# A graph layer's start: three of ten zero-fills on another queue, and edge attributes loaded two groups ahead

**Trace summary.** One profiled execution on the slowest core, in us unless ns is written; L12 is line 12 of the kernel. 1 busy time (PEld: TensorE's weight loads), 2 busy tenths in 40 slices (PEclk: granted clock), 3 DMA queues, 4 the chain that ended last, 5 costly groups with the idle time before them and its releaser, 6 DMA issues.

```text
span 1605.4 us, 24603 instructions
## 1 busy us (share of the span) xinstructions
PE 1304.5 (81%) x7491; PEld 885.6 (55%) x7491; DVE 938.7 (58%) x2976; ACT 443.3 (28%) x766; POOL 1046.1 (65%) x956
## 2 busy tenths in 40 slices
PE   1008888888888888888887888888999699999996
PEld 1004445445444544555454554455666499999995
DVE  9104455455545545545554554555777478888886
ACT  0001111111111111111111111111222177777776
POOL 8763666666666666666666666664434477888885
PEclk9558899999999999998999999999999899999998
DMA  9994333333333333333333333333333399999996
GB/s 383 404 412 155 92 104 101 103 98 105 101 103 102 98 104 103 98 105 94 106 99 104 102 96 103 104 100 94 112 100 100 128 354 388 383 384 384 380 389 226
DMA packets 156843, 284.94 MB, mean 177 GB/s; under 512 B 28047, under 2 KB 92323, under 8 KB 156709
## 3 DMA queue, kind: packets, MB, share of 16 engines
q1 hardware_dynamic: 110020, 162.78, 31.5%
q10 hardware_dynamic: 21600, 68.32, 10.6%
q0 software_dynamic: 25088, 52.23, 10.6%
HBM read 188.31 MB, written 94.91 MB: 176 GB/s over the span
## 4 chain that ended last, share of the span: by engine, by line
PE 31%; DVE 29%; another core or an unknown queue 28%; issue 8%; SPq 3%; DMA 1%; POOL 0%; ACT 0%; ACTq 0%; POOLq 0%
DVE junk L761 14%; PE psum L549 9%; DVE onehot L753 6%; PE psum L559 6%; PE psum L546 5%; DVE pick L743 4%; DVE xsT L734 3%; PE psum L488 2%; PE psum L502 1%; PE psum L505 1%; PE psum L514 1%; PE psum L530 1%; PE psum L525 1%; PE psum L518 1%
## 5 line engine op out<-in xcount | busy, mean ns | idle before, releaser
L340 POOL DMA_INDIRECT x_src<-x_d,idx_src x392 | 391.8, 999 | 281.6 <-PE psum L476 144.0
L381 POOL DMA_INDIRECT table<-q,pos x392 | 398.5, 1017 | 196.2 <-issue 113.4
L761 DVE CUSTOM_DVE_ANT_0 junk<-onehot,psum 128x625 f16<-128x625 f16 x392 | 299.9, 801 | 69.4 <-PE psum L505 62.7
L776 DVE COPY q<-psum 128x512 f32<-128x512 f32 x98 | 67.8, 692 | 465.2 <-remote 441.5
L502 PE MATMUL psum<-onehot,after 128*128 128x512 f16 (+1 forms) x780 | 180.8, 315 | 159.4 <-DVE rank L761 157.8
L488 PEld LDWEIGHTS psum<-pick,window 128*128 128x128 f32 x1568 | 205.4, 204 | 108.7 <-issue 108.7
L488 PE MATMUL psum<-pick,window 128*128 128x128 f32 x1568 | 202.0, 284 | 46.0 <-issue 46.0
L502 PEld LDWEIGHTS psum<-onehot,after 128*128 128x128 f16 x780 | 54.6, 100 | 286.6 <-issue 272.3
L505 PE MATMUL psum<-onehot,before 128*128 128x512 f16 (+1 forms) x784 | 185.2, 321 | 0.0
L441 POOL TENSOR_TENSOR rstd<-var_eps,minus_half 128x5 f32<-128x5 f32 (+1 forms) x79 | 134.5, 1704 | 71.0 <-DVE var_eps L821 71.0
L590 ACT ACTIVATE hT<-psum,b_e 128x512 f32<-128x512 f32 x98 | 67.3, 687 | 363.7 <-remote 170.3
(11 more groups left out here) (92 smaller groups left out, 1524.9 us busy)
## 6 DMA issues: line engine op xcount, KB each, us to landing
window<-x_d SPq DMA_DIRECT2D x392, 128.0 KB
slots_in<-table SPq DMA_DIRECT2D x79, 528.0 KB, 6.2
table<-empty ACTq DMA_DIRECT2D x9, 4224.0 KB
x_in<-x_d SPq DMA_DIRECT2D x78, 320.0 KB, 4.9
xT_in<-xT_d SPq DMA_DIRECT2D x78, 320.0 KB, 5.2
out<-y_out ACTq DMA_DIRECT2D x78, 320.0 KB, 5.3
place<-place_dram SPq DMA_DIRECT2D x98, 128.0 KB
x_src<-x_d,idx_src POOLq DMA_INDIRECT x392
```

What stands on the lines that cost most here:

```text
L340: pool.indirect_dma_start(rows, None, x[:, :], bass.IndirectOffsetOnAxis(ap=idx[:, g * TILES + t:g * TILES + t + 1], axis=0)).then_inc(don ...
L381: pool.indirect_dma_start(table[:, :], bass.IndirectOffsetOnAxis(ap=pos[:, g * TILES + t:g * TILES + t + 1], axis=0), q[g % Q][:, t, :], None,
L761: V.tensor_tensor_reduce(out=junk[t % 2][:], in0=onehot[g % 2][:, t, :], in1=p_rank[t % 2], scale=-step if t % 2 else step, scalar=0.0, op ...
```

**Old kernel.**

| quantity | value |
|---|---|
| median of 3 runs | 1607.53 us (1601.69 to 1609.44) |
| profiled execution, its own time | 1606.88 us |
| span of its profile | 1605.4 us |
| TensorE busy | 1304.5 us, 81% of the span |
| VectorE busy | 938.7 us, 58% |
| GpSimd busy | 1046.1 us, 65% |
| transfers of the program | 284.94 MB, mean 177 GB/s |
| rate in the first three of 40 slices (0 to 120 us) | 383, 404 and 412 GB/s |
| rate in the middle slices | about 100 GB/s |

**Task.**

```python
edge_input = jnp.concatenate([x[row], x[col], edge_attr], axis=-1)
h = jax.nn.silu(edge_input @ eW1 + eb1)
m_ij = jax.nn.silu(h @ eW2 + eb2)
agg = jax.ops.segment_sum(m_ij, row, num_segments=x.shape[0])
node_input = jnp.concatenate([x, agg], axis=-1)
update = jax.nn.silu(node_input @ nW1 + nb1) @ nW2 + nb2
y = x + update
out = _layernorm(x + y, axis=-1)
```

**Change tried.** SyncE issues the last three of the ten fills, after the weights and the first two attribute tiles; ScalarE issues the other seven. In the loop SyncE loads the attributes of group g + 2 after the windows of that group, where it loaded those of group g before them.

```diff
+ACT_FILLS = 7
...
             sp.dma_start(idx_dst[:], dst_idx).then_inc(s_idx_dst, 16)
 
+            def fill(b, n):
+                sp.dma_start(slot_rows(b, n), empty[:].unsqueeze(1).to_broadcast([P, n, BUCKETS_IN_BLOCK * ROW])
+                             ).then_inc(s_fill, 16)
+
+            def load_attr(g):
+                if g >= GROUPS:
+                    return
+                wait(sp, s_h_mm, g - 1)
+                sp.dma_start(attr[g % 2][:], attrT[:, g * GROUP:(g + 1) * GROUP]).then_inc(s_attr[g % 2], 16)
+
+            for g in range(2):
+                load_attr(g)
+            sp.wait_ge(s_empty, 2)
+            for b, n in FILL_BLOCKS[ACT_FILLS:]:
+                fill(b, n)
             sp.wait_ge(s_place_b, 2)
...
                 for g in range(GROUPS):
-                    load_attr(g)
                     load_windows(g + 2)
+                    load_attr(g + 2)
                     load_place(place_dram[min(g + 3, GROUPS - 1)], g + 3)
...
             act.wait_ge(s_empty, 2)
-            for b, n in FILL_BLOCKS:
+            for b, n in FILL_BLOCKS[:ACT_FILLS]:
```

More of the change, by code:

```diff
@@ L264, in load_place @@
                 sp.dma_start(place[g % 2][:], rows.partition_broadcast(P)).then_inc(s_place[g % 2], 16)
-            def load_attr(g):
-                wait(sp, s_h_mm, g - 1)
-                sp.dma_start(attr[g % 2][:], attrT[:, g * GROUP:(g + 1) * GROUP]).then_inc(s_attr[g % 2], 16)
             def load_windows(g):
```

**Outcome.** New time over old: 1.0108, so slower.

The changed kernel takes 1621.71 us (median of 9 runs, 1618.92 to 1626.61), the kernel before 1604.95 us (median of 10): a ratio of 1.0108, 95% interval 1.0091 to 1.0126. That is some 17 us slower. The profiled execution of the changed kernel took 1616.67 us, 5 us less than its median, so the first two profiles are only 9.8 us apart. TensorE's mean granted clock was higher in both profiles of the changed kernel (0.942 and 0.934) than in both of the kernel before (0.923 and 0.924), so a lower clock does not explain the loss.

The account below looks back on a forecast made before the run. The prediction took the loop's start, held by the first attribute tile while the transfer engines were full with the fill, as the bound. Starting 4 to 5 us earlier gave 1607.5 - 5 = 1602.5 us, range 1592 to 1612 us.

Parts of the forecast that it names:

- in the loop's steady state nothing changes: Main loop: the place load moves later by half a group, still stands a group ahead of its use; no change in time.
- The split's cost: Before the loop: plan's writes and first windows queue behind three fills of 4.2 MB each; windows start at 100 us.
- the sum that gave the loop's start: ScalarE's seven fills end at 118 to 120 us; remaining windows, a place and its landing add about 4: near 123 us.
- the fill's end: Before the loop: transfer engines are full, share 1.03 at 411 GB/s, so splitting does not move the end, about 121 us.
- The strongest way to slower: Before the loop: SyncE's queue gets less than half, its fills end near 118 us; loop starts near 145, kernel 1625 us.
- The attribute tile's wait: Before the loop's first matmul at 127.68 us: idle behind the first attribute tile, at most 33.42 us removed.
- the slow issue: Window issue before the loop: four took 23.80 and 25.19 us while the fill ran, 4.95 us once it was over.

**Why the prediction was wrong.**

It forecast 1602.5 us, 5 us faster, in a range of 1592 to 1612 us. Measured were 1621.71 us, 17 us slower than the 1604.95 us of before.

**What the 17 us are made of.** By kernels that hold one part of the change each, the new order of loads in the loop costs 0.5 to 0.6% (8 to 10 us), and the fills on SyncE's queue cost 0.7 to 0.8% (12 to 13 us). Against that the two early attribute tiles gain 0.25 to 0.35% (4 to 6 us). Split by time it is about 10 us between the first and the last scatter, and the rest ahead of the first scatter. The prediction had the loop at nothing and the head, all that comes before the first scatter, at 4 to 5 us gained. Both terms failed.

**The step that failed first: "in the loop's steady state nothing changes".** The prediction saw that the place load moves half a group later and still stands a group ahead of its use, and took that for free. It checked whether the data come in time, not what the load now coincides with. This is the main cause of the net slowdown, about 10 of the 17 us: from the first to the last scatter the loop takes 1122.9 us instead of 1113.2 us in one pair of profiles on one chip, and 1122.3 instead of 1112.3 us in another pair. The attribute load of group g + 2 waits for the hidden-layer product of group g, the newest, and SyncE works in order, so place and windows wait behind it and all three go out together under GpSimd's gathers. With nothing changed but the attributes loaded one group ahead, so that this wait was always met, the loop took 1111.1 us and the kernel 1.0028 of before, where the changed kernel beside it took 1.0115. With the old loop order put back and the rest of the change kept it took 1.0047, where the changed kernel took 1.0108, and 10 of 70 counted rounds were long instead of 35. A round runs from the first scatter of one group to that of the next, and is called long from 12.3 us on.

Shown is the wait as the cause. How the loads' new time makes a round take 12.5 us instead of 12.0 us is not. It goes with ScalarE's copy of the destination rows: in the changed kernel that copy waits 382.0 us in total with no releaser named, before 221.3 us, and 221.6 us with the attributes one group ahead. The 36 long rounds of the changed kernel are exactly the rounds in which the copy starts 4 us or more after the first scatter. Whether the place or the windows delay it, and by what way, was not tried.

**The split's cost: right path, terms too small.** The prediction had the plan's writes (they hold where the windows start) and with them the first windows wait behind SyncE's three fills, and so they did. It let those fills start at 19 us, move some 180 GB/s and end near 88 us. They moved 12.4 MB in 26.6 to 95.0 us, which is 182 GB/s, so the share of the engines was right and the end 7 us late. From there to the first window it counted 12 us; it was 16.8 us in one execution and 23.7 us in the other, with windows from 111.75 and 119.02 us on, not 100. It let the other seven fills end at 118 to 120 us and the loop start 4 us behind them; they ended at 125.7 and 124.2 us, and the loop started 4.1 and 5.8 us behind them. So of the sum that gave the loop's start the fill's end was the term most off. Already in the kernel before it stood too early: the last packet of the fill ends at 127.6 us there, not at about 121 us.

What makes the split dear shows beside the kernel with all fills on ScalarE and the new attribute loads kept. There the first windows come at 58.59 us, the hidden-layer product of group 0 is done at 107.6 us, under the fill, and group 1 begins at 130.31 us. With the split group 0 begins only when the fill is over, and group 1 at 138.82 and 142.42 us. The first scatter came at 149.4 us against 157.7 and 161.3 us, and the kernel took 1.0024 of before against 1.0108 and 1.0115. The strongest way to slower that the prediction named, SyncE's queue starved and the loop starting at 145 us, did not happen: from 20 to 70 us its queue had 42.4% of the engines beside ScalarE's 50.6%. That its 1625 us lie near the measured time is chance.

**The attribute tile's wait: right that it held the loop's start, wrong that the loop would start earlier without it.** The prediction put the loop's start near 123 us, 4 to 5 us earlier; it was 129.82 us where it had been 127.68 us, and in the later pair 130.05 us where it had been 123.53 us. Taken alone, the two early tiles brought the kernel to 0.9975 of before, 4 us, though the tile had been waited for 33.42 us. Even there ScalarE, busy issuing fills until 103.94 us, was the next thing in the way, and behind it a wait of ScalarE until 121.32 us whose releaser is not known.

**The fill's end.** The prediction said that splitting the fill does not move its end, since the transfer engines are full. The share was 1.03 before and after, at 411 and 414 GB/s. The Trainium skill, "DMA: Bandwidth & Descriptors", section "Issuing engines are not separate DMA queues", says that issuing from several engines saves only the time to issue; the trace agrees, with nothing gained in rate. The end did come 2.0 and 4.4 us earlier in the two pairs. The windows of groups 0 and 1, 1 MB in all, moved under the fill before and move only at its end now; whether that is the reason was not tried.

**What to carry to other kernels.**

A load that is put further ahead into the same two buffers must wait for a newer consumer to free its buffer, and on an engine that issues in order everything behind it inherits that wait. Check for each load behind it when it goes out and what else goes out at that moment, not only whether it still lands in time. And a short transfer whose landing gates a chain doesn't belong behind megabytes in the same queue: here 1.5 KB took 31 us. Three parts with effects of a quarter to nearly one per cent each were hidden in one change; only running them alone told them apart.

**What the runs showed of the hardware that was not expected.**

- SyncE's issue of four windows took 25.27 us from 87.53 us on in the kernel in which SyncE's three fills came only behind the windows of groups 0 and 1, though from 100 to 112 us the transfer engines were busy only 0.25 of the time. A full set of transfer engines is therefore not the whole reason for the slow issue that the prediction read from the kernel before. GpSimd was issuing gathers in that time (8.95 us busy of the 12). Against gathers as the only reason stands the kernel before: its gathers pause at 113.9 us, and from the seventh window's issue (112.7 us) to the eighth's (120.4 us) it still took 7.7 us. The reason stays open.
- With gathers and scatters both in a round the loop takes mostly about 12.0 or 12.5 us; behind the last gather, with scatters alone, it takes 9.1 us a round, and also in the first rounds, with gathers alone. GpSimd's eight issues are about 10.1 us of the round, but VectorE's copy of the messages waits as well. In the kernel before, in the middle and then behind the last gather (timeline of VectorE):

```profile
614.50 0.69 DVE L776 COPY q<-psum 128x512 f32<-128x512 f32 x1 [5.56 <-remote]
```

```profile
1130.38 0.69 DVE L776 COPY q<-psum 128x512 f32<-128x512 f32 x1 [0.62 <-PE psum L530]
```

- The kernel before had medians of 1604.95, 1594.29 and 1607.14 us in three sets of runs. The last two sets came from different chips, 0.8% apart, which is as much as the effects studied here; times of different chips are therefore not compared as they are.
